# Seven block products from the second batch on, with four stage-1 banks and operand sums on GpSimd

**Profile.** One profiled execution on the slowest core, in us unless ns is written; L12 is line 12 of the kernel. 1 busy time (PEld: TensorE's weight loads), 2 busy tenths in 40 slices (PEclk: granted clock), 3 DMA queues, 4 the chain that ended last, 5 costly groups with the idle time before them and its releaser, 6 DMA issues.

```text
span 433.3 us, 7571 instructions
## 1 busy us (share of the span) xinstructions
PE 415.9 (96%) x2822; PEld 383.0 (88%) x2822; DVE 282.1 (65%) x712; ACT 174.8 (40%) x378; POOL 16.5 (4%) x26
## 2 busy tenths in 40 slices
PE   7999979899999889999999999999999999999996
PEld 4889979899999879978998799987999789987996
DVE  2779994671815798467865788556875678656833
ACT  3467253551643436133632346133551336324320
POOL 0031420000001000000000000000000000000000
PEclk9999999999999999999999999999999999999999
DMA  7997615542039411274305622085213742073002
GB/s 245 393 387 252 212 60 153 192 142 98 1 99 347 151 38 61 89 245 154 97 2 196 199 94 98 9 282 168 91 36 107 240 141 97 2 227 113 1 2 97
DMA packets 35172, 60.85 MB, mean 140 GB/s; under 512 B 4032, under 2 KB 10560, under 8 KB 35136
## 3 DMA queue, kind: packets, MB, share of 16 engines
q1 hardware_dynamic: 34560, 59.33, 41.5%
q10 hardware_dynamic: 576, 1.05, 0.8%
HBM read 51.97 MB, written 8.39 MB: 139 GB/s over the span
## 4 chain that ended last, share of the span: by engine, by line
PE 52%; DVE 23%; DMA 11%; ACT 6%; SPq 4%; issue 2%; POOL 1%; DVEq 0%; ACTq 0%
PE ps L877 29%; DMA a_raw<-w_adapt 9%; DVE a_hl L544 8%; PE ps L825 7%; PE ps L845 6%; PE ps L813 4%; ACT a_hl L389 3%; PE ps L815 3%; DVE w_hl L544 2%; DVE x_raw L564 2%; DVE y_hl L544 2%; DVE x_raw L562 2%; PE ps L810 2%; SPq L256 2%; DVE early_hl L544 1%
## 5 line engine op out<-in xcount | busy, mean ns | idle before, releaser
L815 PE MATMUL ps<-x_hl,a_hl 128*128 128x256 f32 x464 | 129.7, 280 | 0.0
L813 PE MATMUL ps<-x_hl,a_hl 128*128 128x512 f32 x320 | 118.1, 408 | 0.7
L544 DVE TENSOR_TENSOR a_hl<-a_raw,a_hl 128x512 fp32r<-128x512 f32 x116 | 76.6, 695 | 61.5 <-ACT a_hl L389 61.5
L815 PEld LDWEIGHTS ps<-x_hl,a_hl 128*128 128x128 f32 x464 | 87.7, 189 | 0.0
L877 PE MATMUL ps<-w_hl,s_hl 128*128 128x290 f32 x576 | 80.3, 298 | 1.9 <-DVE s_hl L544 1.2
L813 PEld LDWEIGHTS ps<-x_hl,a_hl 128*128 128x128 f32 x320 | 60.0, 187 | 24.4 <-DVE a_hl L544 6.6
L877 PEld LDWEIGHTS ps<-w_hl,s_hl 128*128 128x128 f32 x576 | 78.1, 189 | 2.3 <-DVE s_hl L544 1.5
L389 ACT CAST a_hl<-a_raw 128x512 fp32r<-128x512 f32 x116 | 67.2, 617 | 18.7 <-DMA a_raw<-w_adapt 18.5
L877 PE MATMUL ps<-w_hl,y_hl 128*128 128x290 f32 x432 | 60.9, 299 | 0.6 <-DVE y_hl L544 0.6
L877 PEld LDWEIGHTS ps<-w_hl,y_hl 128*128 128x128 f32 x432 | 58.6, 189 | 1.0 <-DVE y_hl L544 0.8
L810 PE MATMUL ps<-x_hl,a_hl 128*128 128x256 f32 x144 | 42.8, 297 | 3.8 <-DVE x_raw L560 2.4
(11 more groups left out here) (71 smaller groups left out, 404.5 us busy)
## 6 DMA issues: line engine op xcount, KB each, us to landing
a_raw<-w_adapt SPq DMA_DIRECT2D x117, 256.0 KB, 3.4
x_raw<-xT SPq DMA_DIRECT2D x28, 256.0 KB, 4.2
out<-out_sb SPq DMA_DIRECT2D x16, 384.0 KB, 3.5
w_raw<-w_res SPq DMA_DIRECT2D x16, 290.0 KB, 6.0
w_raw<-w_res SPq DMA_DIRECT2D x16, 162.0 KB, 5.0
early_raw<-w_adapt SPq DMA_DIRECT2D x10, 256.0 KB, 5.9
w_raw<-w_res SPq DMA_DIRECT2D x16, 128.0 KB, 5.1
out<-out_sb SPq DMA_DIRECT2D x16, 128.0 KB, 4.0
```

The costliest lines, as they stand in the source:

```text
L544: return nc.vector.tensor_tensor(to, raw, high.bitcast(F32), ALU.subtract)
L813: nc.tensor.matmul(bank, a_h, x_hl[:, k, :, :].rearrange("p h n -> p (h n)"), start=(k == 0), stop=False)
L815: last = nc.tensor.matmul(bank[:, 0:TOK], a_l, x_hl[:, k, 0, :], start=False, stop=(k == K - 1))
```

**Old kernel.**

| | before |
|---|---|
| median of 3 runs | 435.19 us |
| profiled execution, its own time | 435.04 us |
| span of the profile | 433.3 us |
| TensorE matmuls busy | 415.9 us (96%) |
| TensorE weight loads busy | 383.0 us (88%) |
| VectorE busy | 282.1 us (65%) |
| ScalarE busy | 174.8 us (40%) |
| GpSimd busy | 16.5 us (4%) |
| granted TensorE clock | 0.998 |

**Task.**

```python
w = weight[adapter_ids]                              # (8, 1024, 1024)
y = x + jnp.einsum('bij,bkj->bik', x, w)             # stage 1
base = jnp.einsum('btd,od->bto', y, W)               # stage 2
logits = jnp.einsum('btd,ed->bte', y, Wr) + bias     # bias 5.0 at the batch's language
gates = softmax over the two largest logits, 0 elsewhere
h = jnp.einsum('btd,erd->bter', y, A)
out = y + base + 2.0 * jnp.einsum('bter,bte,eor->bto', h, gates, B)
```

**Patch.**

`PLAIN` goes from 2 to 1: batch 1 takes the seven-product form, and the 512-column form of stage 1 begins with batch 2. Stage 1 cycles through four PSUM banks instead of two. The sums that make T1 to T4 move from VectorE to GpSimd, and their splits to batch 1. In stage 1 after batch 0 ScalarE rounds one half row ahead of `high_y` and one behind it, and half rows are split one earlier. In batch 0 the half rows are split two further ahead. Each half of a store is issued behind its own load of a half row. The language bias is computed within stage 1 of batch 0. The core of the diff:

```diff
-PLAIN = 2
+PLAIN = 1
+        def stage1_bank(o):
+            return (CD, CD + 1, CB, CB + 1)[o % 4]
...
@@ sync
-            def store(b, t):
-                wait_evac(sp, b, 4 * t + 3)
+            def store(b, t, part):
...
-                load_a(b, a_id, RING)
-                store(b - 1, 0)
-                load_a(b, a_id, RING + 1)
-                load_a(b, a_id, RING + 2)
-                store(b - 1, 1)
-                for m in range(RING + 3, 2 * OT):
+                for m in range(RING, 2 * OT):
                     load_a(b, a_id, m)
-                    if b == PLAIN and m < RING + 3 + KC:
-                        load_t4(m - RING - 3)
+                    at = m - RING
+                    if at in (0, 2, 4, 6):
+                        store(b - 1, at // 4, at // 2 % 2)
+                    elif b == PLAIN and at // 2 < KC:
+                        load_t4(at // 2)
...
@@ gpsimd
+            def sum_t(k):
+                t1, t2, t3 = (w_raw[op][:, k, 1, :] for op in (T1, T2, T3))
+                pool.wait_ge(t_diag, sum(T_DIAG[:k + 1]))
+                nc.gpsimd.tensor_tensor(t3, t3, t1, ALU.subtract).then_inc(t_sum, 1)
+                pool.wait_ge(t_sum, 3 * k + 1)
+                nc.gpsimd.tensor_tensor(t1, t1, t2, ALU.subtract).then_inc(t_sum, 1)
+                pool.wait_ge(t_sum, 3 * k + 2)
+                nc.gpsimd.tensor_tensor(t2, t3, t2, ALU.add).then_inc(t_sum, 1)
+            def sum_t4(k):
+                pool.wait_ge(t4_diag, sum(T4_DIAG[:k + 1]))
+                pool.wait_ge(t_sum, 3 * k + 3)
+                t4 = w_raw[T4][:, k, 1, :]
+                nc.gpsimd.tensor_tensor(t4, t4, w_raw[T2][:, k, 1, :], ALU.subtract).then_inc(t4_sum, 1)
...
@@ scalar, stage1
+                    if b == 0:
+                        for m in (2 * o + RING + 2, 2 * o + RING + 3):
+                            if m < 2 * OT:
+                                high_a(b, m)
+                        high_y(b, o)
+                        if o >= 2:
+                            high_w(o - 2)
+                        continue
+                    m = 2 * o + 4
+                    if RING <= m < 2 * OT:
+                        high_a(b, m)
                     high_y(b, o)
-                    for m in (2 * o + 5, 2 * o + 6):
-                        if RING <= m < 2 * OT:
-                            high_a(b, m)
-                    if b == 0 and o >= 3:
-                        high_w(o - 3)
-                    if b == 1:
-                        high_t(T3 if o < KC else T1, o % KC)
-                    if b == PLAIN and o >= KC:
-                        high_t(T4, o - KC)
+                    if RING <= m < 2 * OT:
+                        high_a(b, m + 1)
+                    if b == PLAIN:
+                        high_t(T3 if o < KC else T2, o % KC)
+                        if o >= KC:
+                            high_t(T4, o - KC)
...
@@ vector, stage1
+                    if b > 0:
+                        for m in (2 * o + 4, 2 * o + 5):
+                            if RING <= m < 2 * OT:
+                                low_a(b, m)
                     low_y(b, o)
...
                     if b == PLAIN:
-                        if 3 <= o < 3 + KC:
-                            sum_t4(o - 3)
-                        if o >= 5:
-                            low_t(T2, o - 5)
+                        low_t(T3 if o < KC else T2, o % KC)
...
@@ vector, stage2_plain (b == 0)
-                    sum_t(0)
-                    sum_t(1)
...
-                    sum_t(2)
...
-                    sum_t(3)
...
@@ vector, stage2
-                if b == PLAIN:
-                    low_t(T2, KC - 1)
...
                 gates(b, 0)
+                if b == PLAIN:
+                    for k in range(KC):
+                        low_t(T1, k)
...
@@ tensor, stage1
-                    bank = ps[:, CD + o % 2, :]
-                    if o >= 2:
-                        pe.wait_ge(y_sum, b * OT + o - 1)
+                    bank = ps[:, stage1_bank(o), :]
+                    if o >= 4:
+                        pe.wait_ge(y_sum, b * OT + o - 3)
                     else:
-                        wait_bank(pe, b - 1, CD + o)
+                        wait_bank(pe, b - 1, stage1_bank(o))
```

More of the change, by code:

```diff
@@ L280, in load_b @@
                 sp.dma_start(b_raw[:, 1, D - TURN:D], b_lora[:, 0:TURN]).then_inc(b_in, 16)
-            def store(b, t):
-                wait_evac(sp, b, 4 * t + 3)
+            def store(b, t, part):
                 rows = slice(t * P, (t + 1) * P)
-                sp.dma_start(out[b, rows, TURN:D], out_sb[:, t, AR:AR + D - TURN]).then_inc(stored[t], 16)
-                sp.dma_start(out[b, rows, 0:TURN], out_sb[:, t, ROW - TURN:ROW]).then_inc(stored[t], 16)
+                if part == 0:
+                    wait_evac(sp, b, 4 * t + 3)
+                    sp.dma_start(out[b, rows, TURN:D], out_sb[:, t, AR:AR + D - TURN]).then_inc(stored[t], 16)
+                else:
+                    sp.dma_start(out[b, rows, 0:TURN], out_sb[:, t, ROW - TURN:ROW]).then_inc(stored[t], 16)
             a_id = adapter(0)
@@ L329, in _ @@
             for t in range(NT):
-                store(NB - 1, t)
+                store(NB - 1, t, 0)
+                store(NB - 1, t, 1)
             for t in range(NT):
@@ L353, in add_identity @@
                         nc.gpsimd.tensor_tensor(to, to, ident[:, first:first + n], ALU.add).then_inc(done, 1)
+            T_DIAG = [sum(s == 1 for j in (k, k + KC) for s, *_ in diagonal(j)) + sum(s == 0 for s, *_ in diagonal(k))
+                      for k in range(KC)]
+            T4_DIAG = [sum(s == 0 for s, *_ in diagonal(k + KC)) for k in range(KC)]
+            def sum_t(k):
[11 more added lines that the diff above has]
+                nc.gpsimd.tensor_tensor(t4, t4, w_raw[T2][:, k, 1, :], ALU.subtract).then_inc(t4_sum, 1)
             for k in range(K):
@@ L363, in _ @@
                 add_identity(T2, k, 0, t_diag)
+                sum_t(k)
             for k in range(KC):
@@ L367, in _ @@
                 add_identity(T4, k + KC, 0, t4_diag)
+                sum_t4(k)
         @block.scalar
@@ L467, in stage2_plain @@
                 if b == 0:
-                    for k in range(5, K):
+                    for k in range(OT - 2, K):
                         high_w(k)
@@ L478, in stage2_plain @@
                     high_x(b + 1, i)
-                if b == 1:
-                    high_t(T2, 0)
                 for piece in range(4):
@@ L483, in stage2_plain @@
                 high_hgT(b, 1)
-                if b == 1:
-                    for k in range(1, KC):
-                        high_t(T2, k)
                 for piece in range(4, 8):
@@ L495, in stage2 @@
                     high_s(b, s)
+                if b == PLAIN:
+                    for k in range(KC):
+                        high_t(T1, k)
                 snapshot(b, "u2", 0)
@@ L530, in _ @@
             high_x(0, 3)
-            for m in range(ASIS + 1, RING):
+            for m in range(ASIS + 1, RING + 2):
                 high_a(0, m)
@@ L557, in sum_y @@
                 dve.wait_ge(half_done, b * 2 * OT + 2 * o + 2)
+                if b == 0 and o == 0:
+                    dve.wait_ge(x_split, XP)
                 y = x_raw[:, o, :]
                 if b <= PLAIN:
-                    nc.vector.tensor_tensor(y, ps[:, CD + o % 2, 0:TOK], y, ALU.add).then_inc(y_sum, 1)
+                    nc.vector.tensor_tensor(y, ps[:, stage1_bank(o), 0:TOK], y, ALU.add).then_inc(y_sum, 1)
                 else:
-                    nc.vector.tensor_tensor(y, ps[:, CD + o % 2, 0:TOK], y, ALU.add).then_inc(y_part, 1)
+                    nc.vector.tensor_tensor(y, ps[:, stage1_bank(o), 0:TOK], y, ALU.add).then_inc(y_part, 1)
                     dve.wait_ge(y_part, (b - PLAIN - 1) * OT + o + 1)
-                    nc.vector.tensor_tensor(y, ps[:, CD + o % 2, TOK:2 * TOK], y, ALU.add).then_inc(y_sum, 1)
+                    nc.vector.tensor_tensor(y, ps[:, stage1_bank(o), TOK:2 * TOK], y, ALU.add).then_inc(y_sum, 1)
             def low_y(b, o):
@@ L583, in low_b @@
                 low(b_hl[:, 1, :], b_raw[:, 1, :], b_hl[:, 0, :]).then_inc(b_split, 1)
[L585 to L602, removed]
             def low_t(op, k):
@@ L682, in finish, with language_bias @@
                                         ALU.add).then_inc(evac, 1)
+            def language_bias():
+                dve.wait_ge(consts, 4)
+                dve.wait_ge(lang_in, 16)
+                nc.vector.tensor_tensor(bias[:].rearrange("p (b e) -> p b e", b=NB),
+                                        out_sb[:, 1, 0:NB * NE].rearrange("p (b e) -> p b e", b=NB),
+                                        lang_sb[:].rearrange("p (b e) -> p b e", e=1).to_broadcast([P, NB, NE]),
+                                        ALU.is_equal).then_inc(bias_done, 1)
+                dve.wait_ge(bias_done, 1)
```

(29 more changed lines are left out.)

**Effect.** The edit saved 3.7% of the run time.

The changed kernel took 421.35 us (median of 4 runs, 416.53 to 424.83) against 435.94 us for the kernel before. The ratio is 0.9627, with a 95% interval of 0.9526 to 0.9728: faster by 3.7%, some 16 us, where 25 us were forecast.

A forecast was written before the change was run, and what follows sets the result against it. TensorE was taken to bound the kernel, busy for 50.21 of 50.30 us in a late batch. The terms summed to 24 us saved, giving 411 us; the forecast took 410 us, range 402 to 421.

The forecast's parts named there:

- the step that failed: Batch 0: T sums leave VectorE ahead of the gates, ending the LoRA matmul's 2.7 us wait, minus 2.5 us.
- Batches 3 to 7 get back 2.0 us each from their short waits: Stage 1 waits of 2.4 us a batch: earlier rounding and four banks return 2.0 us in each of six batches.
- Batch 2 takes the form of the later batches: Batch 2: 512-column matmul in stage 1, T preparation gone to batch 1; 55.20 to 50.30 us, minus 4.9.
- Batch 1 loses an eighth product: Batch 1: one of eight products goes, 56.00 to 55.20 us; GpSimd's sums and deeper banks return about 2.7 us more.
- Stage 1 of batch 0 gives 1 us: Batch 0: 1 us more from its stage 1, beside the 2.5 us from the sums of T.
- a risk to GpSimd's time alone: GpSimd sums take 5 us each beside busy VectorE; batch 1 waits some 30 us for T4, about 440 us; slower 0.07.

**Why the prediction was right in its direction and wrong in its size.**

The main cause of the gain is the order of the half rows in stage 1. With ScalarE and VectorE put back to the old order alone, the kernel took 430.69 us instead of 420.09, so 10.6 of the 16 us hang on the order. What kept the gain from being 25 us is GpSimd's sums: shortened to eight columns, with every wait kept, the kernel took 410.21 us, 9.9 us less. The measured 420.09 us lies only 1 us inside the forecast range of 402 to 421 us, and it is the width of the range that covers the step that failed.

- *Batches 3 to 7 get back 2.0 us each from their short waits.* Right in size: they took 240.88 instead of 251.03 us, and TensorE is busy for the whole of them. Two causes were given, that ScalarE rounds the next half row before y and that four banks let TensorE run ahead; the order was the one. With two banks in the new order a late batch still took 48.05 us, while with four banks in the old order it took 49.6 us, against 50.2 us before. VectorE's time for one tile fell from 3.18 us in the old order to 2.77 us, since it waits 0.36 instead of 0.89 us for half rows that ScalarE rounds.
- *Batch 2 takes the form of the later batches.* Right: 55.20 to 48.10 us. Expected were 4.9 us for the form and 2.0 us for the shorter waits, 48.3 us.
- *Batch 1 loses an eighth product, and GpSimd's sums and the banks return 2.7 us of its gaps, 3.5 us in all.* Wrong: it went from 55.90 to 58.34 us. Its gaps grew instead, as the next point tells. With seven products from the third batch on, as before, and all else changed, the kernel took 424.9 us (420.09 with them), and batches 1 and 2 together 108.3 instead of 106.4 us. The seven products move the preparation of T, with its gaps, from one batch to the other, and save 2 to 5 us.
- *The sums of T leave VectorE, which frees batch 0 by 2.5 us, and GpSimd finishes them in time.* This is the step that failed: it put the cost of GpSimd's sums to VectorE at nothing. The sizes of the sums were right: each took 1.4 to 2.3 us, where 1.5 to 2 were estimated, and T1 to T3 were ready at 69.9 us. But they did not leave VectorE alone. A VectorE operation with both operands in SBUF that starts while a sum runs gets on only when the sum ends: 1.47 instead of 0.22 us for eight columns, 1.53 instead of 0.28 us for a split of 128 columns, 6.46 us for four splits of W that took 3.06 us with the sums shortened. TensorE waits for these splits, 3.3 us in batch 0 and 5.0 us in batch 1, and after the longest wait the granted clock averaged 0.59 for 4.2 us, which cost an estimated 1.5 us more. The wait of the LoRA matmul, 2.7 us before, was to go with the sums; it was still 1.9 us. That the reading is to blame was shown by giving GpSimd, beside the shortened sums, index writes that fill nearly the missing time and read nothing: the kernel took 411.83 us. A row of the trace before could have warned, and the prediction named it: three additions of GpSimd that took 6.60 us beside a busy VectorE. It was read as a risk to GpSimd's time alone, and not as two engines that hold each other up; in that row GpSimd was the one that waited, while VectorE's eight splits beside it took 5.46 us, their usual pace.
- *Stage 1 of batch 0 gives 1 us.* It gave 2.6 us (26.70 to 24.10), and stage 2 lost 2.45 us to the hold-up (32.94 to 35.39); with the sums shortened batch 0 ended at 61.90 instead of 67.09 us. In the profiled executions the four banks carry the gain of stage 1: with two it ended at 34.97 us, with four at 31.70 us, before the change at 34.30 us.

The forecast of 410 us is nearly what the kernel takes without the hold-up, 410.21 us, but the single terms agree less well than their sum: batch 0 then gains 5.3 us where 3.5 were forecast, batch 1 2.3 where 3.5 were, batch 2 7.1 where 6.9 were, and batches 3 to 7 10.8 where 10 were. That the total comes so close is in part luck.

Put back on VectorE, the sums cost about the same: 417.95 us (416.56 to 421.07), with batches 0 and 1 ending at 126.12 instead of 125.43 us in the profiled executions, of which an estimated 3.4 us went to a lower clock. So the move to GpSimd brought nothing that these runs can tell. What stays open is how the 16 us divide exactly: the order (10.6), the seven products (2 to 5) and the banks (4.8 by medians whose ranges overlap, none of it in the late batches) were each measured by taking them away alone, and need not add up, since each shifts what GpSimd's sums hit. The spread stores, the moved language bias and the longer lead in batch 0 were not tried alone, and the order was tried together with the one half row of lead that belongs to it.

**What to carry to other kernels.**

Work moved from VectorE to GpSimd is not free to VectorE: count every VectorE instruction with two SBUF operands that starts while it runs as held until it ends, and put such work where VectorE has slack or reads PSUM (advice from the rows; no run here tried it). In a loop in which two engines hand work to each other, look first at what the later one waits for inside a single round. Rounding an operand that is already there ahead of one that is not won over 10 us here, and in that order twice the banks won nothing in the late batches.

**What the runs showed of the hardware.**

GpSimd's sum of 128 x 580 f32 took 1.41 to 1.46 us undisturbed and up to 2.30 us beside VectorE; the same sum took 0.76 us on VectorE. The hold-up goes both ways, and it is a matter of reading: even a sum of eight columns, 0.20 us when undisturbed, took up to 1.06 us beside VectorE's splits. Index writes of 160 columns, 0.26 to 0.27 us each, neither delayed VectorE nor were delayed. VectorE's operations with one operand in PSUM kept their time beside a sum (0.29 us for 128 columns, 0.41 us for 256). A wait of TensorE could cost more than its length: idle times of 1.5 and 3.1 us were followed by a granted clock of 0.59 over 4.2 us, an estimated 1.5 us more. It did not always: in stage 2 of batch 0 of the same kernel idle times of 1.3 and 2.1 us were followed by no fall, and a wait of 2.7 us ahead of the LoRA matmul came with none in the kernel before, but with a mean clock of 0.65 over 9.8 us with the sums back on VectorE. What decides between them stays open.
